# Forming one weight matrix's maximum over partitions ahead of another's splits in a transformer block with eight experts

**Profiler page.** The page is one execution under the profiler, slowest core; times in us unless marked ns, Lnnn a source line. Parts: engine busy times, 40 slices in busy tenths (PEclk is TensorE's granted clock), DMA queues, the critical chain, the costliest instruction groups (busy, mean ns, idle before and its releaser), DMA issues.

```text
span 3062.3 us, 50504 instructions
## 1 busy us (share of the span) xinstructions
PE 2758.1 (90%) x19443; PEld 1522.3 (50%) x19443; DVE 2187.8 (71%) x3769; ACT 1603.7 (52%) x2605; POOL 1161.9 (38%) x892
## 2 busy tenths in 40 slices
PE   5999999999997999969969996996998799699998
PEld 3677767767776444424424442442443344244444
DVE  6666666676666777758858884885887688488777
ACT  2666666566565211435535553553555355355565
POOL 1777767767674377023123104112311410231000
PEclk8999999999999999989989997998999899799999
DMA  4334334344333000000000000000000000001001
GB/s 152 95 113 118 102 100 116 94 110 111 91 105 96 23 21 1 28 14 15 15 14 15 15 1 14 15 15 14 15 15 1 15 15 13 14 1 47 9 1 56
DMA packets 90238, 139.53 MB, mean 46 GB/s; under 512 B 6288, under 2 KB 52368, under 8 KB 89744
## 3 DMA queue, kind: packets, MB, share of 16 engines
q1 hardware_dynamic: 90000, 136.35, 15.0%
HBM read 94.38 MB, written 41.94 MB: 45 GB/s over the span
## 4 chain that ended last, share of the span: by engine, by line
PE 54%; DVE 4%; POOL 4%; issue 4%; ACT 1%; DVEq 0%; POOLq 0%; ACTq 0%
PE bank L85 14%; PE bank L87 14%; PE bank L86 14%; PE bank L1442 4%; PE bank L1443 4%; PE bank L1444 4%; DVE acc L1687 1%; POOL late L1916 1%; POOL odd_up L1916 1%; DVE mid L1839 1%; POOL w_f L1927 1%; DVE w_even L1839 0%; POOL odd_up L1915 0%; POOL w_even L1915 0%; DVE mid_lo L1847 0%
## 5 line engine op out<-in xcount | busy, mean ns | idle before, releaser
L1583 ACT ACTIVATE held<-bank 128x512 f32<-128x512 f32 x672 | 400.8, 596 | 666.8 <-DVE mid L1830 291.0
L1205 POOL TENSOR_TENSOR p_lo<-p,p_hi 128x1280 f16<-128x1280 f32 x128 | 342.1, 2673 | 200.5 <-ACT p_hi L1076 200.1
L1830 DVE TENSOR_TENSOR w_f<-bank,held 128x512 f32<-128x512 f32 x448 | 301.4, 685 | 64.3 <-PE bank L87 62.4
L1927 POOL TENSOR_SCALAR w_f<-w_f,w_alpha 128x512 f32<-128x512 f32 x84 | 70.5, 854 | 665.0 <-DVE w_alpha L195 665.0
L1594 ACT ACTIVATE w_f<-w_f,g_unscale 128x512 f32<-128x512 f32 x448 | 308.7, 714 | 15.2 <-DVE w_f L1830 8.0
L1830 DVE TENSOR_TENSOR mid<-bank,held 128x512 f32<-128x512 f32 x299 | 204.6, 690 | 141.5 <-PE bank L87 113.5
L85 PE MATMUL bank<-mid_hi,w_even 128*128 128x512 f16 x512 | 195.7, 382 | 89.7 <-DVE mid_lo L1847 88.8
L85 PE MATMUL bank<-mid_hi,odd_down 128*128 128x512 f16 x512 | 195.7, 382 | 88.1 <-DVE mid_lo L1847 88.1
L1069 ACT ACTIVATE p<-bank,logit_scale 128x384 f32<-128x384 f32 (+1 forms) x384 | 209.6, 618 | 102.7 <-PE bank L697 99.0
L843 DVE TENSOR_REDUCE row_max<-bank 128x1 f32<-128x128 f32 (+3 forms) x512 | 227.7, 484 | 36.3 <-PE bank L675 31.3
L1606 ACT ACTIVATE mid_hi<-mid 128x512 f16<-128x512 f32 x299 | 183.3, 625 | 121.1 <-DVE mid L1839 116.7
(11 more groups left out here) (308 smaller groups left out, 7345.6 us busy)
## 6 DMA issues: line engine op xcount, KB each, us to landing
rows<-qk_split SPq DMA_DIRECT2D x64, 512.0 KB, 3.6
w_even<-rows SPq DMA_DIRECT2D x128, 256.0 KB, 4.3
w_even<-rows SPq DMA_DIRECT2D x128, 128.0 KB, 2.7
w_f<-wg SPq DMA_DIRECT2D x8, 1024.0 KB, 4.9
w_f<-wu SPq DMA_DIRECT2D x8, 1024.0 KB, 5.0
w_f<-wd SPq DMA_DIRECT2D x8, 1024.0 KB, 5.5
late<-x SPq DMA_DIRECT2D x8, 512.0 KB, 6.2
x<-late SPq DMA_DIRECT2D x8, 512.0 KB, 3.8
```

The source lines that it names most:

```text
L1205: nc.gpsimd.tensor_tensor(p_lo[:, h % 2, :], p32[:, h % 2, :], p_hi[:, h % 2, :], ALU.subtract).then_inc(p_lo_done, 1)
L1583: nc.scalar.activation(held[:, 2 + i if k == 2 else i], x_bank[i][:], ACT.Copy).then_inc(x_held[i], 1)
L1830: nc.vector.tensor_tensor(to, side[:], held_of(c, i), ALU.add).then_inc(read, 1)
```

**Timings so far.**

- time, median of 3 runs (lowest to highest): 3063.84 us (3061.97 to 3064.49)
- profiled execution: time, span: 3064.06 us, 3062.3 us
- busy in the span: TensorE, VectorE, ScalarE, GpSimd: 90%, 71%, 52%, 38%
- mean granted clock of TensorE: 0.962 of 2.4 GHz

**Reference program.**

```python
def expert_step(acc, w):
    wg, wu, wd = w
    h = jax.nn.silu(x @ wg) * (x @ wu)
    return (acc + h @ wd, None)
acc, _ = jax.lax.scan(expert_step, jnp.zeros_like(x), (Wg, Wu, Wd))
```

**Change tried.**

`reduce_amax` is taken out of `scaled` and called on its own in GpSimd's order. For expert 1 each call stays directly ahead of its split. For experts 2 to 7 the up matrix's call comes right behind the gate's, ahead of the gate's scaling and split; the down matrix's call stays directly ahead of its split.

```diff
+                    def reduce(e, i):
+                        reduce_amax(pool, 3 * e + i, spare[:])
+
                     def scaled(e, i):
 
                         n = 3 * e + i
                         slot, turn_no = stage_slot(e, i)
-                        reduce_amax(pool, n, spare[:])
                         pool.wait_ge(slot_in[slot], 16 * (turn_no + 1))
                         pool.wait_ge(alpha_done, n + 1)
...
+                    reduce(1, 0)
                     split_up(1, 0)
                     turn_tokens(0, four)
+                    reduce(1, 1)
                     split_up(1, 1)
                     turn_tokens(1, four)
+                    reduce(1, 2)
                     split_down(1)
...
                     for e in range(2, E):
+                        reduce(e, 0)
+                        reduce(e, 1)
                         split_up(e, 0)
                         split_up(e, 1)
+                        reduce(e, 2)
                         split_down(e)
```

**Estimate beforehand.** TensorE was taken to bound the stage wherever it isn't stopped by VectorE's wait for GpSimd's up maximum. From 3064.06 us, minus 189.8 for the stalls, plus 3.5 for sharing, came 2877.8 us, range 2870 to 2891.

**Outcome.** Run time went down by 6.2%.

The changed kernel takes 2873.89 us in the median of four runs (2873.48 to 2877.72), against 3063.48 us for the kernel before (here also of four runs): a ratio of 0.9384, 95% interval 0.9368 to 0.9401. The forecast was 2877.8 us, with a range from 2870 to 2891. The profiled execution took 2874.12 us, 189.9 us less than the profiled one of before.

The account below looks back on a forecast made before the run.

Parts of the forecast that it names:

- The bound: Later experts' loop: TensorE bounds it wherever it isn't stopped, so time taken off the stops comes off the end.
- The stall's worth: VectorE's wait at find_bound for GpSimd's up maximum, once in each of six experts: 31.6 us each, 189.8 us in all.
- The wait goes wholly: Quad 5's find_bound: the up maximum stands at 1569.7, 8.3 us before VectorE asks, so the wait disappears.
- One of its signs: GpSimd in the later experts: its up maximum would start some 2 us after quad 4's column maxima.
- What is queued behind: Behind the gate's split: up scaling just in time, down load 24 us to spare, down maximum 16 us to spare.
- The added cost: Gate's split now beside VectorE: 0.5 us in five experts, 1.0 us in the first, 3.5 us total, bounds 0 to 17.4.
- Sharing as a rival: Four quads with GpSimd beside VectorE: 1.7 to 5.6 us per split, 2884 to about 2908 us; chance 0.12.
- The rule of the Trainium skill: Shared VectorE/GpSimd ports lock exclusively for whole instructions; losing all eight VectorE operations would give 2920 us instead of 2878.
- The wait moving: VectorE would stand at the down matrix's find_bound in quad 11: 2908 to 3000 us; chance 0.05.
- no change: VectorE would stand as long at the same place for another reason: 3064 us; chance 0.02.
- slower: GpSimd's two splits blocked by VectorE, over 100 us together; 110 us would give 3124 us; chance 0.02.

Follow-up runs that it names:

- the later asking: Kernel before, GpSimd's order kept; VectorE asks for the up bound in quad 8, the down bound in quad 13 (experts 3 to 7): 2901.93 us, ratio 0.9473.
- the shorter wait: Changed kernel with the up maximum placed behind the gate's scaling and ahead of its split, in all six experts: 2943.03 us, ratio 0.9607.
- four repetitions: Changed kernel with the gate matrix multiplied by one four times more between scaling and split (experts 2 to 7): 2888.53 us, ratio 0.9432.
- without the gate's split: Changed kernel with two operations replacing nearly all of the gate matrix's split for experts 3 to 7: 2875.09 us, ratio 0.9385.
- ten repetitions: Changed kernel with the gate matrix multiplied by one ten times more between scaling and split: 2966.91 us, ratio 0.9684.

**Why the prediction was right, point by point.**

*The bound.* TensorE bounds the stage wherever it isn't stopped: shown by the row after, 1370.58 us busy of 1376.00, and by the time that followed the stops.

*The stall's worth, 189.8 us.* The six experts became 189.5 us shorter, so all but 0.3 us of it arrived at the end. That the wait itself was the price is shown twice, by the later asking and by the shorter wait.

*The wait goes wholly.* The maximum stands 8.0 us before it is asked for; the forecast had 8.3. One of its signs was off: GpSimd's step was to start some 2 us after the column maxima of quad 4, but its small addition starts 0.1 us behind them and the maximum itself 6.7 us (6.5 us by the earlier trace rows).

*What is queued behind.* The gate's split beside VectorE took 28.1 us instead of the 26.5 taken from the earlier trace rows. That used up the 1.8 us by which GpSimd was to be free ahead of the up factor: it came free 0.04 us behind it. This margin was too thin, and it cost nothing: with four repetitions the up split starts 16.7 us behind its factor, and nothing waits for it. The down maximum had 15.5 us to spare (forecast 16). The load is issued at 1576.77; with the 5.5 us of the earlier trace rows it is in 23 us before quad 9 begins at 1605.39 (forecast 24 us). The runs with repetitions bear the later margins out: four of them, 16.0 us, cause no wait, and ten cause a wait of 12.2 us for the load. Why the split takes 1.6 us longer in quads 5 and 6 than it did in 7 and 8 was not tried.

*The added cost, 3.5 us.* This term was mis-sized; it measured 0.3 us, the 189.8 us of the stall less the 189.5 that arrived. (Its upper bound of 2.9 us a split is 13.39 - 10.40 = 3.0 by the rows that it goes by, which moves the range's high end by half a microsecond.) The first of the six experts pays about the 1.0 us that was forecast: its quads 7 and 8 take 31.65 us, 1.2 us longer than the 30.49 us that they take undisturbed. The five others were to pay 0.5 us each because "quads 7 and 8 now follow with less slack"; their four quads take 58.0 us where the up split alone made 58.23, so they pay nothing and gain 0.2 us. The step that missed is that quads 7 and 8 would follow with less slack. VectorE does come 1.5 us late out of quads 5 and 6, which last 13.92 + 14.36 = 28.28 us against 26.75 without the gate's split, but TensorE is busy through both. Quad 7 is then that much shorter (13.89 against 15.74 us before), and quad 8 about as long: the delay that the up split by itself makes in quad 7 has come earlier, and the two don't add up. Quads 5 to 7 together take 42.17 us, against 42.47 without the gate's split. Where the 0.2 us of gain come from was not tried. The other 0.6 us of the 3.7 between forecast and profiled run lie ahead of the loop, whose first gate sum comes at 1246.40 instead of 1246.99; the change does not touch that part.

*Sharing as a rival.* It didn't take place here, although the collection quad saw 14 us of GpSimd where it had 11.3 before. With 17.1 us the price over four undisturbed quads is 2.8 us, so the rival's mechanism is real, and its place is the quad with the collection and the start of the next. The rule of the Trainium skill ("SBUF — State Buffer", section "SBUF: two separate sides": the shared ports are an exclusive lock) gave a split of 38 us when it was taken as the loss of all eight operations of VectorE; the trace has 28.1 us against the 22 us without VectorE, so the split is slowed, but by less than that.

*The wait moving, no change, slower.* None took place. A moved wait became real when ten repetitions used up the room behind the split, in quad 9 and for the load, not in quad 11 for the maximum as the rival had it.

**What to carry to other kernels.**

When an engine in the middle of a tight loop asks for a short result from a queue in order, look at what stands ahead of that result in the queue: a result that takes 7 us had 22 us of split in front of it, and the loop paid for both. Either side can be moved; taking the short result first and asking later were worth nearly the same for each stop that they removed, 31.6 and 32.2 us. Then place the long work that now runs beside the loop in turns where the sharing engine has room: a split cost nothing in turns without the collection and 0.8 to 1 us where it met the collection, and 2.8 us there with more of GpSimd's work in that turn.

**What the runs showed of the hardware.**

TensorE restarts at the lower of its two levels, 1.2 GHz instead of 2.4, after a stop of 8.6 us as well as after one of 29.6. The first fence is from the kernel before, the second from the run with the short wait: the first matmul behind the stop (with the stop in brackets), then the window of the matmuls up to the rise, where the granted clock is 0.50.

```profile
1609.33 0.58 PE L85 MATMUL bank<-mid_hi,w_even 128*128 128x512 f16 x1 [29.59 <-DVE mid_lo L1847]
...
1609.33:1613.60 4.27, 4.27 (x11) 1.48 (x12) 2.55 (x5) 1.84 (x3) 0.00 (x0) 0.50 0.02 4
```

```profile
1568.85 0.58 PE L85 MATMUL bank<-mid_hi,w_even 128*128 128x512 f16 x1 [8.61 <-DVE mid_lo L1847]
...
1568.85:1572.42 3.57, 3.57 (x9) 1.28 (x10) 2.32 (x4) 1.82 (x3) 0.00 (x0) 0.50 0.02 5
```

In the run with the short wait the matmuls came 0.43 us apart from 1568.85 to 1572.42, and then 0.22 us apart. At 0.21 us of loss each, that is about 2 us for a stop of either length. With the stop of 8.6 us it makes about 10.5 of the 11.5 us that a stop costs there on average; the last microsecond was not traced.

GpSimd has a lead of 5.75 to 8.1 us in front of each maximum over partitions in the timelines above, in which it waits for nothing that the profile shows. It was 7.5 and 8.1 us directly behind a split, and 5.75 to 6.0 us behind the scaling and after 21 us of idle time. It is most of the 7 us that a maximum takes, so a place for it must be found ahead of the engine that asks.
